# A non-local block on one core: another order of loads, splits and pools ahead of the loop

### Which function is being tuned?

```python
q = einsum('bchw,dc->bdhw', x, theta_w) + theta_b           # 1024 queries
xpool = maxpool2(x)                                         # 256 positions
k = einsum('bchw,dc->bdhw', xpool, phi_w) + phi_b
v = einsum('bchw,dc->bdhw', xpool, g_w) + g_b
p = softmax(einsum('bdn,bdm->bnm', q, k) * 256 ** -0.5)
vp = einsum('bdm,bnm->bdn', v, p)
out = einsum('bdhw,cd->bchw', vp, z_w) + z_b + x
```

### What was edited?

Ahead of the loop only; what the loop and the steps behind it do is the same. All of theta is loaded ahead of the second chunk of x, and g behind all of half 1. VectorE takes the low part of the first chunk and of both pooled halves, GpSimd the low parts of chunks 0 and 1 of half 1. The low parts of phi are made two before and two after the max-pools of half 1, those of g two before and two after the low part of the keys. ScalarE makes the high part of the keys ahead of two of the four sums of z. The maxima, the exponentials and the normalization of half 1 move from step 1 into step 0, the exponentials ahead of attention's copy and the second and third splits of attention behind it; step 1 then starts VectorE with a transpose. TensorE's fillers go from 56, 14, 16 and 32 matmuls to 52, none, none and 12.

```diff
@@ -282,17 +282,18 @@
                     sp.dma_start(out_v[image_of(turn, s), s % 2, :, TB + 2 * j:TB + 2 * j + 2, :], x_bot[:, 2 * j:2 * j + 2, :]).then_inc(
                         bot_stored[j], 16)
 
-            for c in range(CH):
-                load_weights(THETA, c)
+            load_weights(THETA, 0)
+            load_x(0, 0, 0)
+            for p in range(1, PIECES):
+                load_weights(THETA, p)
+            for c in range(1, CH):
                 load_x(0, 0, c)
             for p in range(PIECES):
                 load_weights(PHI, p)
-            load_x(0, 1, 0)
-            load_x(0, 1, 1)
+            for c in range(CH):
+                load_x(0, 1, c)
             for p in range(PIECES):
                 load_weights(G, p)
-            load_x(0, 1, 2)
-            load_x(0, 1, 3)
             for p in range(PIECES):
                 sp.dma_start(x_bot[:, p, :], z_dram[p // 2, p % 2]).then_inc(z_loaded[p], 16)
             for c in range(CH):
...
@@ -396,8 +397,11 @@
             def hi_z(i, source, scale=1.0):
                 nc.scalar.activation(zw[HI][:, i, :], source, ACT.Copy, scale=scale).then_inc(z_hi, 1)
 
-            for c in range(CH):
-                hi_weights(THETA, c)
+            hi_weights(THETA, 0)
+            hi_x(0, 0, 0)
+            for p in range(1, PIECES):
+                hi_weights(THETA, p)
+            for c in range(1, CH):
                 hi_x(0, 0, c)
             for p in range(PIECES):
                 hi_weights(PHI, p)
...
@@ -415,11 +419,14 @@
                 act.wait_ge(z_loaded[p], 16)
                 hi_z(i, x_bot[:, p, :], -1.0 if i == A22N else 1.0)
             hi_x(0, 2, 0)
-            for n, i in enumerate((S1, S3, S2, S4)):
+            for n, i in enumerate((S1, S3)):
                 act.wait_ge(z_sum, n + 1)
                 hi_z(i, z_sums(n))
             act.wait_ge(phi_bias_ready, 1)
             hi_k(0)
+            for n, i in ((2, S2), (3, S4)):
+                act.wait_ge(z_sum, n + 1)
+                hi_z(i, z_sums(n))
             hi_x(0, 2, 1)
 
             def exps(turn, s):
...
@@ -447,9 +454,13 @@
                 bias_top(turn, s)
                 hi_pt(turn, s)
                 hi_x(turn, s + 2, 3)
+                exps(turn, s + 1)
                 act.wait_ge(z_ready, 7)
                 copy_att(turn, s)
                 hi_att(turn, s, 0)
+                normalize(turn, s + 1)
+                hi_att(turn, s, 1)
+                hi_att(turn, s, 2)
                 hi_pooled(turn, s + 2, pooled[:, :, :])
 
             def step_even(turn, s):
...
@@ -478,10 +489,11 @@
 
             def step_odd(turn, s):
                 more, next_x = exists(turn, s, 1), exists(turn, s, 2)
-                exps(turn, s)
-                hi_att(turn, s - 1, 1)
-                normalize(turn, s)
-                hi_att(turn, s - 1, 2)
+                if begun(turn, s, 2):
+                    exps(turn, s)
+                    hi_att(turn, s - 1, 1)
+                    normalize(turn, s)
+                    hi_att(turn, s - 1, 2)
                 if next_x:
                     hi_x(turn, s + 2, 0)
                 if next_x:
...
@@ -552,10 +564,12 @@
                 difference(T4, T2, B21)
                 difference(T3, B22, B12)
 
-            for c in range(CH):
+            pool.wait_ge(x_ready, 1)
+            for c in range(1, CH):
                 lo_x(0, 0, c)
-            lo_pooled(0, 0)
-            pool.wait_ge(x_ready, CH + 2)
+            lo_x(0, 1, 0)
+            lo_x(0, 1, 1)
+            pool.wait_ge(xp_ready, 2)
             lo_x(0, 1, 2)
             lo_x(0, 1, 3)
             lo_x(0, 2, 0)
...
@@ -566,14 +580,17 @@
                 lo_pt(turn, s)
                 lo_x(turn, s + 2, 3)
                 blocks(turn, s)
+                lo_att(turn, s, 1)
+                lo_att(turn, s, 2)
                 lo_pooled(turn, s + 2)
 
             def step(turn, s):
                 if not begun(turn, s, 1):
                     return step_first(turn, s)
                 next_x = exists(turn, s, 2)
-                lo_att(turn, s - 1, 1)
-                lo_att(turn, s - 1, 2)
+                if begun(turn, s, 2):
+                    lo_att(turn, s - 1, 1)
+                    lo_att(turn, s - 1, 2)
                 if next_x:
                     lo_x(turn, s + 2, 0)
                     lo_x(turn, s + 2, 1)
...
@@ -677,36 +694,37 @@
                     nc.vector.scalar_tensor_tensor(out=zw[LO][:, i, :], in0=source, scalar=-1.0 if i == A22N else 1.0,
                                                    in1=raw(zw[HI][:, i, :]), op0=ALU.mult, op1=ALU.subtract).then_inc(z_ready, 1)
 
-            def lo_x(c):
-
-                dve.wait_ge(x_hi, CH + c + 1)
-                dve.wait_ge(x_ready, CH + c)
-                hi, lo = x_split(1, c)
-                nc.vector.tensor_tensor(flat(lo), flat(x_chunk(1, c)), raw(flat(hi)), ALU.subtract).then_inc(x_ready, 1)
-
             nc.vector.memset(still[:, :], 0.0).then_inc(still_ready, 1)
+            dve.wait_ge(bias_loaded, 16)
+            nc.vector.tensor_scalar(phi_bias[:, :], bias[:, PH_B:PH_B + DT], SCALE, None,
+                                    ALU.mult).then_inc(phi_bias_ready, 1)
+            lo_weights(THETA, 0)
+            dve.wait_ge(x_hi, 1)
+            nc.vector.tensor_tensor(flat(x_split(0, 0)[LO]), flat(x_chunk(0, 0)), raw(flat(x_split(0, 0)[HI])),
+                                    ALU.subtract).then_inc(x_ready, 1)
+            for p in range(1, PIECES):
+                lo_weights(THETA, p)
             for c in range(CH):
-                lo_weights(THETA, c)
                 max_pool(0, 0, c, pooled)
-            max_pool(0, 1, 0, pt_raw)
-            max_pool(0, 1, 1, pt_raw)
-            lo_x(0)
-            for p in range(PIECES):
+            for p in range(PIECES // 2):
                 lo_weights(PHI, p)
-            lo_x(1)
-            max_pool(0, 1, 2, pt_raw)
-            max_pool(0, 1, 3, pt_raw)
+            for c in range(CH):
+                max_pool(0, 1, c, pt_raw)
+            for p in range(PIECES // 2, PIECES):
+                lo_weights(PHI, p)
+            dve.wait_ge(xp_hi, 1)
+            nc.vector.tensor_tensor(xp[LO][:, :, :MH], pooled[:, :, :], raw(xp[HI][:, :, :MH]),
+                                    ALU.subtract).then_inc(xp_ready, 1)
             dve.wait_ge(xp_hi, 2)
             nc.vector.tensor_tensor(xp[LO][:, :, MH:], pt_raw[:, :, :].rearrange("p a (b n) -> p (a b) n", n=MH),
                                     raw(xp[HI][:, :, MH:]), ALU.subtract).then_inc(xp_ready, 1)
-            dve.wait_ge(bias_loaded, 16)
-            nc.vector.tensor_scalar(phi_bias[:, :], bias[:, PH_B:PH_B + DT], SCALE, None,
-                                    ALU.mult).then_inc(phi_bias_ready, 1)
             lo_q(0, 0)
             sum_z()
+            for p in range(PIECES // 2):
+                lo_weights(G, p)
             dve.wait_ge(phi_bias_ready, 1)
             lo_k(0)
-            for p in range(PIECES):
+            for p in range(PIECES // 2, PIECES):
                 lo_weights(G, p)
 
             def max_scores(turn, s):
...
@@ -737,8 +755,10 @@
                 transpose_probs(turn, s, 2)
                 transpose_probs(turn, s, 3)
                 lo_z((5, 6))
+                max_scores(turn, s + 1)
                 for c in range(CH):
                     pool_ahead(turn, s, c)
+                invert(turn, s + 1)
 
             def step_even(turn, s):
                 max_scores(turn, s)
...
@@ -762,18 +782,31 @@
                 add(turn, s - 1, C21)
 
             def step_odd(turn, s):
-                max_scores(turn, s)
-                pool_ahead(turn, s, 0)
-                invert(turn, s)
-                pool_ahead(turn, s, 1)
-                add(turn, s - 1, A_TOP)
-                transpose_probs(turn, s, 0)
-                pool_ahead(turn, s, 2)
-                pool_ahead(turn, s, 3)
-                add(turn, s - 1, U_TOP)
-                transpose_probs(turn, s, 1)
-                add(turn, s - 1, C11)
-                add(turn, s - 1, V_BOT)
+                if begun(turn, s, 2):
+                    max_scores(turn, s)
+                    pool_ahead(turn, s, 0)
+                    invert(turn, s)
+                    pool_ahead(turn, s, 1)
+                    add(turn, s - 1, A_TOP)
+                    transpose_probs(turn, s, 0)
+                    pool_ahead(turn, s, 2)
+                    pool_ahead(turn, s, 3)
+                    add(turn, s - 1, U_TOP)
+                    transpose_probs(turn, s, 1)
+                    add(turn, s - 1, C11)
+                    add(turn, s - 1, V_BOT)
+                else:
+                    dve.wait_ge(pt_ready, 1)
+                    transpose_probs(turn, s, 0)
+                    add(turn, s - 1, A_TOP)
+                    transpose_probs(turn, s, 1)
+                    add(turn, s - 1, U_TOP)
```

(12 more changed lines are left out.)

### What does the profiler show before the change?

The page is one execution under the profiler, slowest core; times in us unless marked ns, Lnnn a source line. Parts: engine busy times, 40 slices in busy tenths (PEclk is TensorE's granted clock), DMA queues, the critical chain, the costliest instruction groups (busy, mean ns, idle before and its releaser), DMA issues.

```text
span 2093.5 us, 41473 instructions
## 1 busy us (share of the span) xinstructions
PE 2069.6 (99%) x14030; PEld 1912.9 (91%) x14030; DVE 1564.2 (75%) x2620; ACT 1291.6 (62%) x2228; POOL 1376.0 (66%) x833
## 2 busy tenths in 40 slices
PE   8899999999999999999999999999999999999997
PEld 7799999999999999999999999999999999999997
DVE  8787777877777877778777778777778777787765
ACT  5565565665666665656656666656666566566553
POOL 4676666776667766667766667666667666677653
PEclk9999999999999999999999999999999999999999
DMA  6556466555566465565554664555665656655535
GB/s 221 178 174 212 170 201 229 179 202 191 175 214 227 169 209 172 204 220 194 187 206 167 213 236 169 202 179 191 220 209 181 212 168 203 230 176 204 186 117 181
DMA packets 212904, 407.22 MB, mean 195 GB/s; under 512 B 12688, under 2 KB 15760, under 8 KB 212880
## 3 DMA queue, kind: packets, MB, share of 16 engines
q1 hardware_dynamic: 212736, 406.90, 57.0%
q10 hardware_dynamic: 144, 0.01, 0.0%
HBM read 272.64 MB, written 134.22 MB: 194 GB/s over the span
## 4 chain that ended last, share of the span: by engine, by line
PE 94%; DVE 3%; issue 1%; POOL 1%; ACT 1%; DMA 0%; DVEq 0%; SPq 0%; ACTq 0%
PE bank L803 94%; DVE pt_raw L636 1%; DVE x_top L654 0%; DVE x_bot L654 0%; DVE theta_lo L600 0%; DVE pooled L608 0%; DMA x<-x 0%; POOL att_f L536 0%; DVE g_lo L600 0%; POOL att_lo L541 0%; DVE x_split_lo L685 0%; DVE pt_raw L608 0%; ACT probs L435 0%; DVE att_f L667 0%; PE bank L810 0%
## 5 line engine op out<-in xcount | busy, mean ns | idle before, releaser
L523 POOL TENSOR_TENSOR x_split_lo<-x,x_split_hi 128x1024 fp32r<-128x1024 f32 x254 | 612.7, 2418 | 269.5 <-ACT x_split_hi L338 264.8
L803 PE MATMUL bank<-att_hi,z_hi 128*128 128x256 f32 x1792 | 505.0, 282 | 8.7 <-DVE x_bot L654 4.9
L803 PE MATMUL bank<-att_lo,z_hi 128*128 128x256 f32 x1792 | 504.1, 281 | 0.0
L803 PE MATMUL bank<-att_hi,z_lo 128*128 128x256 f32 x1792 | 504.1, 281 | 0.0
L636 DVE STREAM_TRANSPOSE pt_raw<-probs 32x256 f32<-32x256 f32 x1024 | 446.1, 436 | 18.0 <-ACT probs L435 1.5
L803 PE MATMUL bank<-x_split_hi,theta_hi 128*128 128x512 f32 x1024 | 398.9, 390 | 2.6 <-DVE x_split_lo L685 1.6
L803 PE MATMUL bank<-x_split_lo,theta_hi 128*128 128x512 f32 x1024 | 398.4, 389 | 0.0
L803 PE MATMUL bank<-x_split_hi,theta_lo 128*128 128x512 f32 x1024 | 398.4, 389 | 0.0
L654 DVE TENSOR_TENSOR x_top<-bank,x_top 128x512 f32<-128x512 f32 x512 | 335.8, 688 | 80.8 <-PE bank L803 72.8
L541 POOL TENSOR_TENSOR att_lo<-att_f,att_hi 128x512 fp32r<-128x512 f32 (+1 forms) x192 | 284.7, 1490 | 164.7 <-ACT att_hi L377 164.7
L338 ACT ACTIVATE x_split_hi<-x 128x1024 fp32r<-128x1024 f32 x256 | 270.4, 1057 | 152.4 <-PE bank L803 147.7
(11 more groups left out here) (70 smaller groups left out, 4093.1 us busy)
## 6 DMA issues: line engine op xcount, KB each, us to landing
x<-x SPq DMA_DIRECT2D x256, 512.0 KB, 3.9
x_top<-x SPq DMA_DIRECT2D x128, 512.0 KB, 6.9
x_bot<-x SPq DMA_DIRECT2D x128, 512.0 KB, 4.9
out<-x_top SPq DMA_DIRECT2D x128, 512.0 KB, 3.4
out<-x_bot SPq DMA_DIRECT2D x128, 512.0 KB, 6.5
x_top<-theta_wt SPq DMA_DIRECT2D x4, 256.0 KB, 6.3
x_top<-g_wt SPq DMA_DIRECT2D x4, 256.0 KB, 5.9
x_bot<-z_wt SPq DMA_DIRECT2D x4, 256.0 KB, 6.7
```

Of the source, the lines that this page charges most:

```text
L523: nc.gpsimd.tensor_tensor(flat(lo), flat(x_chunk(s, c)), raw(flat(hi)), ALU.subtract).then_inc(x_ready, 1)
L803: last = nc.tensor.matmul(dst, stationary(a), moving(b), start=start and n == 0, stop=stop and n == len(PRODUCTS) - 1, skip_group_check=re ...
```

### How long did it take before?

| | |
|---|---|
| median of 3 runs | 2093.93 us (2092.63 to 2094.81) |
| the profiled execution, its span | 2095.31 us, 2093.5 us |
| mean granted TensorE clock | 0.998 |
| PE busy | 2069.6 us (99%) |
| DVE busy | 1564.2 us (75%) |
| ACT busy | 1291.6 us (62%) |
| POOL busy | 1376.0 us (66%) |
| chain that ended last | PE 94%, DVE 3%, issue 1%, POOL 1%, ACT 1% |

### What happened to the run time?

Run time stayed within half a per cent, down by 0.17%.

The changed kernel took 2090.17 us (median of 22 runs, 2088.10 to 2092.57) against 2093.34 us before (22 runs, 2092.63 to 2096.08). The ratio is 0.9983, with an interval of 0.9978 to 0.9989.

The account below looks back on a forecast made before the run. TensorE was taken to bound the kernel, busy 99% of the span. 6 us before the first attention plus 4 us after it made 10 us off 2093.9, about 2084 us, with a range of 2079 to 2090.

Parts of the forecast that it names:

- The start: Start of the kernel: changes by under 1 us, since GpSimd's low parts of later chunks stay in line.
- The keys' projection 4 us earlier: Before the first attention: keys' projection some 4 us earlier, with half 1 loaded ahead of g and VectorE making pooled low parts.
- The scores 6 us and the values 7 us earlier: Before the first attention: scores 6 us earlier and values 7 us earlier, with no fillers between.
- The first attention 6 us earlier: End of the prologue: attention of half 0, behind the split of its transposed probabilities, 6 us earlier.
- A further 4 us in the step behind it: After the first attention: 4 us back of TensorE's idle time and half clock, as VectorE's adds no longer await the softmax.
- Fillers: Behind the first attention: 32 fillers took 3.24 us, so 20 fewer are about 2 us.
- The clock as the strongest way to a slower kernel: Prologue clock falls to 0.50, GpSimd's pooled low part delays step 1: 8 us lost, 6 gained, 2096 us; slower: 0.04.

### Why the prediction named the right direction and three times the gain

The forecast was 10 us less, 2084 us: 6 us by the first attention and 4 us in the step behind it. Measured were 3.2 us less (2090.17 against 2093.34 us).

**The main cause.** The gain is handed on to the rest of the kernel at two points, the attentions of halves 0 and 1 (TensorE's products of probabilities and values). Each needs the low part of its transposed probabilities, which GpSimd makes last (the split), at the end of a chain over VectorE and ScalarE. The forecast had this chain 6 us earlier at the first attention, and behind it counted back 4 us of TensorE's idle time, fillers and half clock. The first attention began only 3.4 us earlier, at 60.53 in place of 63.95 us, as the low part of the keys, made on VectorE behind other work, came only 3.0 us earlier. From the first attention to the end of the second split the chain became no shorter: 32.1 us before and 32.2 us after, 32.1 us with the new prologue and the old steps, and 31.7 us with the old prologue and the new steps. So behind the first attention no more could be had than the time by which TensorE reached the second attention after the split had ended: 3.3 us before (99.41 against 96.08 us), of which 2.2 us were gained and 1.1 us are left (93.84 against 92.74 us). GpSimd's row for the second split, before:

```profile
93.69 2.39 POOL L533 TENSOR_TENSOR pt_lo<-pt_raw,pt_hi 128x1024 fp32r<-128x1024 f32 x1 [2.54 <-ACT pt_hi L439]
```

and after:

```profile
88.00 2.39 POOL L535 TENSOR_TENSOR x_split_lo<-x,x_split_hi 128x1024 fp32r<-128x1024 f32 x1 [0.75 <-ACT x_split_hi L339]
90.34 2.40 POOL L545 TENSOR_TENSOR pt_lo<-pt_raw,pt_hi 128x1024 fp32r<-128x1024 f32 x1
```

Runs that spared TensorE show that the split is the bound. With fillers in both of its long waits the clock there was full, and TensorE then stood still for 1.75 us until the split ended; the second attention began 0.1 us behind it and the kernel took 2089.16 us. With the add that TensorE waited for moved ahead, its 3.9 us wait became one of 4.7 us for another operand, the second attention again began 0.1 us behind the split, and the kernel took 2092.05 us.

**The start, right in what it hands on.** The prediction said that the start would change by under 1 us, as GpSimd's splits of later chunks stay in line. TensorE's first product starts 1.6 us earlier (8.51 against 10.14 us), then TensorE waits 1.63 us for GpSimd, and ScalarE takes up the queries of half 0 at 20.30 us (20.34 before).

**The keys' projection 4 us earlier, right.** The low parts of the pooled x end at 27.1 in place of 30.8 us, and the projection starts 3.7 us earlier, at 27.24 in place of 30.93 us.

**The scores 6 us and the values 7 us earlier, wrong.** This is the first step that failed. The scores start 3.0 us earlier, at 38.52 in place of 41.55 us, and the values 3.2 us earlier, at 42.96 in place of 46.15 us. The prediction looked at the high part of the keys on ScalarE, and that did come 6.2 us earlier (33.51 against 39.70 us). But the scores need the low part as well, which VectorE makes behind its own sums of z, and that came only 3.0 us earlier (37.60 against 40.62 us). The sums began 4.9 us earlier (29.40 against 34.31 us), after 0.99 us of waiting for the load of z. They took 7.1 us in place of 4.8 us, as two of the four ran 2.89 us each beside GpSimd's splits, where before it was one of four and the others took 0.7 us; and two low parts of g (1.29 us) now stand ahead of the keys' low part. The slow sum of before, and the values after:

```profile
35.51 2.89 DVE L667 TENSOR_TENSOR att_f<-att_f,x_bot 128x512 f32<-128x512 f32 x1
```

```profile
42.96 0.28 PE L836 MATMUL bank<-g_hi,xp_hi 128*128 128x256 f32 x1
```

The low parts of g ended 4.4 us earlier (41.7 against 46.1 us), so here the values waited for the scores, most of which ran at clock 0.50. GpSimd's rows after:

```profile
27.17 8.03 POOL L535 TENSOR_TENSOR x_split_lo<-x,x_split_hi 128x1024 fp32r<-128x1024 f32 x3 [3.85 <-DVE xp_lo L719]
```

Its three splits run from 27.17 to 35.20 us, and both slow sums start beside them (at 30.05 and 32.86 us). With the keys' low part moved up, the third sum came at 36.59 us, just as that run's splits ended (28.60 to 36.65 us), and took 0.68 us. The Trainium skill, page SBUF — State Buffer, section SBUF: two separate sides, says that VectorE with two SBUF inputs and a GpSimd operation that reads SBUF take turns at one pair of ports, and that the later one waits for the whole of the other. The rows here agree: a sum that takes 0.68 us alone takes 2.89 us beside a split, in the kernel before too (at 35.51 us, beside a split from 35.14 us), while the pools, which have one input, keep their pace beside the splits (4.59 us for four at 10.09 us and again at 59.24 us).

**The first attention 6 us earlier, wrong in size.** 3.4 us in the trace, and 2.3 us by the medians when the new prologue was run alone. With the keys' low part moved up between the sums, which took TensorE's wait for it and the half clock behind it out, the first attention came only 1.3 us further forward and the kernel to 2088.82 us, since VectorE's list from the sums over g to the maxima has no gap.

**A further 4 us in the step behind it, wrong in size.** 2.1 us in the trace, 35.46 against 33.31 us between the attentions. With the steps alone changed it was 2.7 us in the trace and 1.5 us by the medians, with an interval that includes no gain. Not all of the 2.1 us is the work of the changed steps: with the new prologue and the old steps, in an execution at full clock, the stretch took 33.39 us, practically the same. In the trace of before, all of its half clock (a loss of 3.4 us) lies between the attentions. The prediction named VectorE's adds, freed of the softmax, as the gain, and the pools of half 3 as what stays. The part that stays is the larger one: once the wait for GpSimd ahead of the pools was gone (7.08 us before), the chain passed over the load of x_bot, the adds, the pools and the transposes at nearly the same length. The chain that ended last, after, from 66 us (its last piece is TensorE behind its 3.9 us wait, which came 1.1 us later than the split):

```profile
66.07 9.59 DMA x_bot<-x
...
79.00 2.33 DVE pooled L625 x2
...
83.19 0.70 DVE x_bot L671
...
84.03 12.01 PE bank L836 x69
```

The 9.59 us of load in it are not what held the gain back: with x_bot loaded ahead of the other tiles the wait for it was gone, the split still ended 31.4 us after the first attention (32.2 us in the changed kernel), and the kernel took 2089.59 us, 0.6 us less.

**Fillers.** 20 fewer were counted as some 2 us. The group shrank from 3.24 to 1.32 us, and TensorE's waits for adds on `x_bot` behind it were 3.9 us in one piece where there had been 3.6 us in two. No run changed the number of these fillers alone. Putting 38 in at the later wait and 24 at the keys' wait did not cost time: the kernel took 1.0 us less.

**The clock as the strongest way to a slower kernel, half right.** The clock did fall once more in the prologue, as the prediction feared when fillers are missing: of the 24 matmuls of the first scores most start 0.21 us apart, at clock 0.50, and the rest 0.11 us apart, at 1.00. The time lost by the clock, (1 - granted clock) summed over the first 104 us, was 5.12 us after and 3.40 us before. In the second stretch this can have cost 1.1 us at most: so much later than the split TensorE reached the attention, and with fillers and full clock it had to wait for the split. The other half, that the later pooled low part on GpSimd holds up step 1, did not come: it ended at 74.3 us both before and after, and VectorE's next pools began at 74.72 us right behind its adds, without a wait.

**What stays open.** The share of the slow sums alone was read from the traces and not run by itself. And the differences among the variants, 0.6 to 1.9 us, are no wider than the intervals of their ratios (about 1.9 us each way), so which variant is the best stays open, and the places of the waits rest on one profile for each kernel. No run shortened the chain to the split itself, so what the kernel would gain by that is not shown.

### What carries over to other kernels?

Before adding up what the busiest engine is spared, find the point at which the gain is handed on and ask which operand lands last there: measure the length of the other engines' chain to it, here 32 us from one attention to the next split, and take that as the shortest time to be had. Idle time and slow clock of the busiest engine in front of that point are worth only what they exceed it by (3.3 us in the trace before: second attention at 99.41, split at 96.08 us). Where an operand has a high and a low part on two engines, follow both: here the high part of the keys came 6.2 us earlier and the low part 3.0 us. Where VectorE's list is without gaps, moving one item up moves another down, and a sum of two SBUF tiles placed beside a GpSimd split took 2.89 in place of 0.68 us.

### What did the runs show of the hardware that was not expected?

The same wait did not always cost the clock. With the new prologue alone TensorE waited 2.8 us for the keys' low part and 2.4 us for an add, and the granted clock stayed at 1.00 through the first 104 us:

```profile
36.00:40.00 4.00, 1.16 (x6) 0.66 (x5) 3.97 (x7) 2.21 (x3) 1.04 (x2) 1.00 0.93 303
...
80.00:84.00 4.00, 1.58 (x15) 1.41 (x13) 3.90 (x9) 4.00 (x8) 4.00 (x3) 1.00 0.69 245
84.00:88.00 4.00, 2.48 (x19) 2.31 (x20) 3.86 (x8) 1.60 (x3) 3.96 (x2) 1.00 0.25 73
```

With the add moved ahead, a wait of 2.7 us for the keys' low part left it at 1.00 too. In the changed kernel a wait of 2.65 us there was followed by 0.50 from 38.5 us. With x_bot loaded first it fell to 0.50 from about 32 us, behind a wait of 2.5 us for a pooled low part. Up to 60 us these last three kernels are one and the same program, and their first attentions began at 61.36, 60.53 and 62.33 us. So executions of one program differ by up to 1.8 us already here, and the difference between two single profiles (5.6 us) overstated that of the medians (3.2 us). The Trainium skill, page TensorE: Matmul & The Clock Gate, section Part 1: The HAM clock gate, says that the clock has two states, 1.2 and 2.4 GHz, and that at a kernel's start the point of change varies between runs of the same kernel. The traces here agree on the two levels, 0.50 and 1.00, and show such a variation in the fall as well.
